# Attention scores: four heads side by side on 32 rows each, in four banks shared with queries and shifts

### What does this kernel compute?

```python
q = x @ wq; k = ctx @ wk; v = ctx @ wv      # 16 heads of 32
logits = (q * 32 ** -0.5) @ k.T + mask      # per head, 154 keys
weights = softmax(logits)
x = x + (weights @ v) @ wo
```

### What was edited?

The four heads of a quad are now scored in one go (`quad`), step by step through four banks: 2, 3, 4 and 5. The fifth unit (`rest`) takes bank 1 for quad 0 (and in the last group), otherwise bank 4. Banks 2 and 3 (and 1) are also those of queries, shifts and transposes, so queries, shifts and turns of the next group get waits for scores that are read out (`before`, `drained`), and quads 2 and 3 wait on `qm_free`. Quad 0 and its rest move from the head of a group's body to the end of the body before, between the output projections. The order of the other parts is new as well, on TensorE and on ScalarE. VectorE and GpSimd are untouched.

```diff
@@ -511,14 +511,20 @@
 
         def score_bank(q, j, last):
 
-            return bank[(4, 5, 2, 3)[(5 * q + j) % 4] if last else 4 + j % 2]
+            return bank[(2, 3, 4, 5, 1 if q == 0 or last else 4)[j]]
 
         def out_bank(t):
 
             return bank[(5, 6, 7, 0)[t]]
 
         def pe_att(pe, layer):
-            def turn(g, tiles):
+            def drained(G, units):
+                if layer == 0:
+                    pe.wait_ge(sem("a_ev"), at(ATT, "a_ev", G, units + 2))
+                else:
+                    pe.wait_ge(sem("p_done"), at(ATT, "p_done", G, units))
+
+            def turn(g, tiles, before=None):
 
                 G = layer * GROUPS + g
                 for t in tiles:
@@ -526,30 +532,34 @@
                     pe.wait_ge(sem("a_te"), at(ATT, "a_te", G, t + 1))
                     if t == 1:
                         pe.wait_ge(sem("o_free"), at(ATT, "o_free", G, 2))
+                    if t == 0 and before is not None:
+                        drained(before, 5)
                     for c in range(C):
                         mm = pe.transpose(bank[1 - t % 2][:, P * c:P * c + P], xn[:, t, c::C], ident[:])
                     mm.then_inc(sem("a_tp"), 1)
 
-            def queries(g, q, chunks=range(C)):
+            def queries(g, q, before=None):
                 G = layer * GROUPS + g
                 u = 6 * q
-                if chunks[0] == 0:
-                    if q == 0:
-                        pe.wait_ge(sem("a_te"), at(ATT, "a_te", G, GT + 2))
-                    pe.wait_ge(sem("qm_free"), at(ATT, "qm_free", G, u + 1))
-                for c in chunks:
+                if q == 0:
+                    pe.wait_ge(sem("a_te"), at(ATT, "a_te", G, GT + 2))
+                pe.wait_ge(sem("qm_free"), at(ATT, "qm_free", G, u + 1))
+                if before is not None and q in (0, 2):
+                    drained(before, (6, None, 16)[q])
+                for c in range(C):
                     mm = pe.matmul(qm(u)[:], wq[:, c, P * q:P * q + P], xnT[:, c, :], start=(c == 0),
                                    stop=(c == C - 1), skip_group_check=True)
-                if chunks[-1] == C - 1:
-                    mm.then_inc(sem("qm_done"), 1)
-
-            def shifts(g, b, q):
+                mm.then_inc(sem("qm_done"), 1)
+
+            def shifts(g, b, q, before=None):
 
                 G = layer * GROUPS + g
                 pe.wait_ge(sem("a_qh"), at(ATT, "a_qh", G, q + 1))
                 for t in range(GT + 1):
                     u = 6 * q + 1 + t
                     pe.wait_ge(sem("qm_free"), at(ATT, "qm_free", G, u + 1))
+                    if before is not None and (q, t) in ((0, 0), (1, 1), (1, 2), (2, 0)):
+                        drained(before, {(0, 0): 7, (1, 1): 11, (1, 2): 12, (2, 0): 17}[q, t])
                     o = qm(u)
                     if t < GT:
                         mm = pe.matmul(o[:], qh[:, q, P * t:P * t + P], kh[:, b, q, 0:4 * KA], start=True, stop=True)
@@ -567,23 +577,18 @@
                                       ident[:])
                 mm.then_inc(sem("a_mt"), 1)
 
-            def drained(G, units):
-                if layer == 0:
-                    pe.wait_ge(sem("a_ev"), at(ATT, "a_ev", G, units + 2))
+            def quad(g, b, q, n=None, last=False):
+
+                G = layer * GROUPS + g
+                if q == 0:
+                    pe.wait_ge(sem("a_mh"), at(ATT, "a_mh", G, 1))
+                    pe.wait_ge(sem("o_free"), at(ATT, "o_free", G, 3))
+                    drained(G, 0)
                 else:
-                    pe.wait_ge(sem("p_done"), at(ATT, "p_done", G, units))
-
-            def pair(g, b, q, i, last=False):
-
-                G = layer * GROUPS + g
-                if i == 0:
-                    pe.wait_ge(sem("qm_free"), at(ATT, "qm_free", G, 6 * q + 5))
-                    if q == 0:
-                        pe.wait_ge(sem("a_mh"), at(ATT, "a_mh", G, 1))
-                        pe.wait_ge(sem("o_free"), at(ATT, "o_free", G, 3))
-                first = 5 * q + 2 * i
-                drained(G, max(first - 2, 0) if last else first)
-                heads = [(j, slice(DH * j, DH * j + DH), slice(KA * j, KA * j + KA)) for j in (2 * i, 2 * i + 1)]
+                    drained(G, 5 * q - 1 if q == 1 or last else 5 * q)
+                if n is not None and q >= 2:
+                    pe.wait_ge(sem("qm_free"), at(ATT, "qm_free", layer * GROUPS + n, 10 if q == 2 else 14))
+                heads = [(j, slice(DH * j, DH * j + DH), slice(KA * j, KA * j + KA)) for j in range(4)]
                 for j, rows, cols in heads:
                     pe.matmul(score_bank(q, j, last)[:], kh[rows, b, q, cols], qh[rows, q, :], start=True, stop=False)
                 for j, rows, cols in heads:
@@ -597,7 +602,10 @@
             def rest(g, b, q, last=False):
 
                 G = layer * GROUPS + g
-                drained(G, 5 * q + 1 if last else 5 * q + 3)
+                if last:
+                    drained(G, 5 * q)
+                elif q > 0:
+                    drained(G, 5 * q + 3)
                 cols = slice(4 * KA, QK)
                 o = score_bank(q, 4, last)
                 pe.matmul(o[:], kh[:, b, q, cols], qh[:, q, :], start=True, stop=False)
@@ -672,46 +680,36 @@
                     queries(g, q)
                     shifts(g, b, q)
                 turn_max(g)
+                quad(g, b, 0)
+                rest(g, b, 0)
 
             def body(g, b, n, bn_, nn):
-                more = n is not None
-                pair(g, b, 0, 0, not more)
-                if more:
-                    turn(n, (0, 1))
-                pair(g, b, 0, 1, not more)
-                if more:
+                G = layer * GROUPS + g
+                if n is None:
+                    for q in range(1, QUADS):
+                        quad(g, b, q, last=True)
+                        rest(g, b, q, last=True)
+                        values(g, b, q - 1)
+                    values(g, b, QUADS - 1)
+                else:
+                    turn(n, (0, 1), G)
+                    quad(g, b, 1)
                     turn(n, (2, 3))
-                rest(g, b, 0, not more)
-                if more:
-                    queries(n, 0, (0, 1))
-                pair(g, b, 1, 0, not more)
-                if more:
-                    queries(n, 0, (2, 3))
-                pair(g, b, 1, 1, not more)
-                if more:
-                    shifts(n, bn_, 0)
-                rest(g, b, 1, not more)
-                values(g, b, 0)
-                pair(g, b, 2, 0, not more)
-                if more:
+                    queries(n, 0, G)
+                    values(g, b, 0)
+                    rest(g, b, 1)
+                    shifts(n, bn_, 0, G)
                     queries(n, 1)
-                pair(g, b, 2, 1, not more)
-                if more:
-                    shifts(n, bn_, 1)
-                rest(g, b, 2, not more)
-                values(g, b, 1)
-                pair(g, b, 3, 0, not more)
-                if more:
-                    queries(n, 2, (0, 1))
-                pair(g, b, 3, 1, not more)
-                if more:
-                    queries(n, 2, (2, 3))
-                rest(g, b, 3, not more)
-                values(g, b, 2)
-                if more:
-                    shifts(n, bn_, 2)
-                values(g, b, 3)
-                if more:
+                    quad(g, b, 2, n)
+                    values(g, b, 1)
+                    rest(g, b, 2)
+                    shifts(n, bn_, 1, G)
+                    quad(g, b, 3, n)
+                    values(g, b, 2)
+                    rest(g, b, 3)
+                    queries(n, 2, G)
+                    shifts(n, bn_, 2, G)
+                    values(g, b, 3)
                     queries(n, 3)
                     shifts(n, bn_, 3)
                 spread_sums(g)
@@ -719,11 +717,15 @@
                 project_high(g, 1)
                 project_low(g, 0)
                 project_low(g, 1)
-                if more:
+                if n is not None:
                     turn_max(n)
-                for t in (2, 3):
-                    project_high(g, t)
-                    project_low(g, t)
+                project_high(g, 2)
+                project_low(g, 2)
+                if n is not None:
+                    quad(n, bn_, 0)
+                    rest(n, bn_, 0)
+                project_high(g, 3)
+                project_low(g, 3)
             pipelined(pe, layer, ahead, body)
...
@@ -778,42 +780,48 @@
                 for q in range(QUADS):
                     high_queries(g, q)
                 high_shift(g)
+                exps(g, 0, range(5))
 
             def body(g, b, n, bn_, nn):
                 G = layer * GROUPS + g
                 more = n is not None
-                exps(g, 0, (0, 1), not more)
+                last = not more
                 if more:
```

(42 more changed lines are left out.)

### What did one profiled run look like?

The page is one execution under the profiler, slowest core; times in us unless marked ns, Lnnn a source line. Parts: engine busy times, 40 slices in busy tenths (PEclk is TensorE's granted clock), DMA queues, the critical chain, the costliest instruction groups (busy, mean ns, idle before and its releaser), DMA issues.

```text
span 2066.2 us, 25963 instructions
## 1 busy us (share of the span) xinstructions
PE 1793.3 (87%) x7070; PEld 937.9 (45%) x7071; DVE 1262.2 (61%) x2693; ACT 825.8 (40%) x1550; POOL 720.5 (35%) x656
## 2 busy tenths in 40 slices
PE   5599999999976579999998689999999986599997
PEld 3245445554543434444444345445554445444443
DVE  5757676776552889999996545544555334634343
ACT  3054455445543855445453323343333443211110
POOL 2154355435544026666667131212212014411111
PEclk8789999999997579999999889999999997599999
DMA  5110110100001289000001000000000006422220
GB/s 162 41 29 16 37 30 14 31 17 10 7 10 40 75 308 371 2 0 0 0 0 41 6 0 1 1 0 1 1 1 0 1 1 273 152 79 73 83 83 28
DMA packets 57215, 104.56 MB, mean 51 GB/s; under 512 B 14382, under 2 KB 18478, under 8 KB 55216
## 3 DMA queue, kind: packets, MB, share of 16 engines
q1 hardware_dynamic: 51456, 86.75, 12.8%
q0 software_dynamic: 5680, 16.85, 2.1%
HBM read 51.60 MB, written 53.82 MB: 51 GB/s over the span
## 4 chain that ended last, share of the span: by engine, by line
PE 64%; DVE 12%; issue 11%; POOL 6%; ACT 5%; DMA 0%; DVEq 0%; ACTq 0%; POOLq 0%; SPq 0%
PE bank L541 10%; PE bank L1569 7%; PE bank L1585 4%; PE bank L1144 3%; DVE mtmp L880 3%; PE bank L629 3%; PE bank L621 3%; PE bank L588 3%; PE bank L625 2%; PE bank L655 2%; PE bank L656 2%; PE bank L665 2%; PE bank L1162 2%; PE bank L1128 2%; PE bank L558 2%
## 5 line engine op out<-in xcount | busy, mean ns | idle before, releaser
L541 PE MATMUL bank<-xnT,wq 128*128 128x512 f32 x512 | 250.3, 624 | 4.3 <-DVE mtmp L880 1.5
L353 POOL TENSOR_TENSOR probs<-probs,mk_a 128x512 f32<-128x512 f32 x128 | 162.8, 1298 | 178.9 <-ACT probs L756 178.8
L541 PEld LDWEIGHTS bank<-xnT,wq 128*128 128x128 f32 x512 | 92.7, 195 | 124.0 <-issue 112.5
L1569 PE MATMUL bank<-w_in,mxT 128*128 x312 | 142.6, 600 | 2.2 <-DVE mxT L1635 2.2
L378 POOL TENSOR_TENSOR rcl<-rc,rch 128x256 fp32r<-128x256 f32 x32 | 23.3, 729 | 343.6 <-ACT rch L822 343.6
L621 PE MATMUL bank<-probs,va 128*32 128x512 f32 x512 | 126.8, 613 | 11.5 <-ACT probs L765 9.8
L758 ACT ACTIVATE probs<-bank 128x512 f32<-128x512 f32 x160 | 87.8, 597 | 115.2 <-PE bank L594 87.0
L856 DVE SCALAR_TENSOR_TENSOR ql<-bank,bq,qh 128x512 fp32r<-128x512 f32 x32 | 24.0, 751 | 175.9 <-ACT qh L741 174.9
L1302 DVE MATCH_REPLACE8 Wk<-m,Wk 128x512 f32<-128x512 f32 x192 | 128.3, 676 | 0.0
L756 ACT ACTIVATE probs<-bank 128x512 f32<-128x512 f32 x160 | 88.3, 596 | 92.9 <-PE bank L594 81.9
L625 PE MATMUL bank<-probs,one_a 128*32 128x512 f32 x512 | 125.0, 613 | 0.0
(11 more groups left out here) (253 smaller groups left out, 3925.6 us busy)
## 6 DMA issues: line engine op xcount, KB each, us to landing
sorted_tokens<-lb SPq DMA_DIRECT2D x3, 8514.0 KB, 48.5
x_res<-sorted_tokens SPq DMA_DIRECT2D x39, 258.0 KB, 2.7
sorted_tokens<-lb SPq DMA_DIRECT2D x1, 8772.0 KB, 57.7
x_res<-in_x SPq DMA_DIRECT2D x8, 1024.0 KB, 5.3
w_in<-in_w_in SPq DMA_DIRECT2D x8, 1024.0 KB, 15.1
w_down<-in_w_down SPq DMA_DIRECT2D x8, 512.0 KB, 15.7
mk_t<-in_mask SPq DMA_DIRECT2D x8, 308.0 KB, 3.0
wk<-in_wk SPq DMA_DIRECT2D x2, 1024.0 KB, 9.2
```

Of the source, the lines that this page charges most:

```text
L353: pool.tensor_tensor(pr[:, u % 10, :], pr[:, u % 10, :], (mk_a if j < 4 else mk_b)[:], ALU.add)\
L541: mm = pe.matmul(qm(u)[:], wq[:, c, P * q:P * q + P], xnT[:, c, :], start=(c == 0), stop=(c == C - 1), skip_group_check=True)
L1569: mm = pe.matmul(bank[2 + j][:], txT[:, j, P * c:P * c + P], w_in_sb[:, bass.ds(e * (C * D) + c * D, D)], start=(c == 0), stop=(c == C - 1))
```

### How fast was the old version?

| | before |
|---|---|
| time, median of 3 | 2066.71 us |
| profiled execution: time, span | 2068.03 us, 2066.2 us |
| TensorE busy over the span | 1793.3 us (87%) |
| VectorE, ScalarE, GpSimd busy | 1262.2, 825.8, 720.5 us |
| layer 0, 100 to 500 us: TensorE, VectorE, ScalarE, GpSimd busy | 370.53, 269.48, 205.33, 192.87 us |
| layer 1, 1300 to 1400 us: the same | 96.81, 50.19, 39.05, 18.30 us |
| layer 1, 1400 to 1500 us: the same | 98.16, 52.77, 37.46, 21.18 us |
| granted TensorE clock: 100 to 500 us, 1300 to 1600 us | 0.96, 1.00 of full |

### What was expected?

TensorE was taken to set the pace of both attention layers: 2066.7 - 64 (quads) + 35 (layer 0 waits) + 8 (layer 1 waits) - 10 (old waits gone) = about 2036 us. Predicted 2038 us, range 2012 to 2064.

### Faster or slower?

New time over old: 1.0081, so slower.

| | before | changed |
|---|---|---|
| time, median of 8 runs | 2067.34 us (2065.72 to 2068.43) | 2085.11 us (2074.47 to 2088.17) |
| ratio, 95% interval | | 1.0081 [1.0069, 1.0092] |
| profiled execution: time, span | 2068.03, 2066.2 us | 2088.17, 2086.4 us |
| TensorE busy over the span | 1793.3 us | 1748.4 us |

What follows compares the result with a forecast made beforehand.

Steps and rivals of the forecast that it cites:

- Four heads on four row strips take 1.2 us instead of 2.22: Score quads, both layers: some 1.0 us saved per quad, 64 us over 4 quads, 8 groups and 2 layers.
- the feared way to 2095 us: Score quads: four strips run no faster than two, 64 us stay, 33 us of waits come on top; chance of slower 0.10.
- Before quad 2 of layer 0 TensorE waits about 2 us, before quad 3 about 1.5 us: Layer 0, each group: quads 2 and 3 wait for VectorE to read shifts, about 2 and 1.5 us.
- Queries 2 and their shifts stand next to each other, and the copy between them lies open: Queries 2, both layers: TensorE waits for ScalarE's copy, about 0.9 us a time, about 1.5 us in layer 0.
- The three forecast waits: Layer 0, each group: about 2 us before quad 2, 1.5 us before quad 3, 1.5 us for the queries 2 copy.
- Some 10 us of old waits for that copy go in layer 0: Layer 0: of the old waits for ScalarE's query copy, up to 2.5 us each, some 10 us disappear.
- The added waits of a group were those three: Both layers: only waits before quad 2, quad 3 and after queries 2 were added, 35 us in layer 0, 8 in layer 1.
- A wait costs its own length: Whole sum: added waits entered as their time alone, 35 us in layer 0 and 8 us in layer 1, without a clock term.
- Layer 1 gives nearly all of the gain: Layer 1: nearly all of the gain lies here, since it hardly waits for VectorE; added waits 8 us.
- 64 / 2 saved: Layer 0: its half of the 64 us of matmul time that the quads were to save in two layers.
- 35 added: Layer 0: new TensorE waits over seven groups, some 35 us.

### Why was the prediction wrong?

The main cause of the 17.8 us more: in layer 0 the new order makes TensorE wait 6.9 us more in every group, above all 2.0 us before the scores of quad 3 and 1.8 us before the values product of quad 2 (values 2). The wait before quad 3 also drops its clock to 1.2 GHz, which costs another 2.8 us. Together that exceeds the 4.6 us of matmul time that a group saves. With layer 0 put back to the old order and layer 1 left as changed, the kernel took 2051.19 us, against 2085.11 us as changed and 2067.88 us before: layer 0 lost 33.9 us and layer 1 gained 16.7 us. The account of six groups of layer 0, worked out from the windows: matmul work 27.7 us less (390.99 to 363.3 us, the latter from the kernel with the wait before quad 3 filled, less its filling), low clock 17.0 us more, idle time 41.5 us more; the sum, 30.8 us, is the measured 450.7 - 419.9 us.

Runs took away two of these parts, the wait before values 2 and the fall of the clock at quad 3. With the wait before values 2 removed and the one before quad 3 filled with unread matmuls, the kernel took 2056.28 us, 28.8 us less than as changed. The length of the wait before quad 3 itself, and the waits before queries 0, queries 1 and a transpose, were taken away by no run: their shares are read from the trace.

Step by step:

- *Four heads on four row strips take 1.2 us instead of 2.22.* Right in its size: 1.13 us. TensorE's busy time in layer 1 fell by 4.6 us a group at full clock, where 4.0 were forecast, so four strips ran no slower than two, and the feared way to 2095 us did not come about. (Its own sum, 2066.7 + 33, is 2100 us.) That the four heads must share each step is not the reason: with the heads two by two, one pair directly behind the other, a quad took 1.15 us.
- *Before quad 2 of layer 0 TensorE waits about 2 us, before quad 3 about 1.5 us.* The mechanism was right, the sizes were off. The first wait is 0.25 us, since a whole query is eight records and takes 3.7 us, where I took the 2 us of a half query for cover. The second is 1.98 us.
- *Queries 2 and their shifts stand next to each other, and the copy between them lies open.* Right in kind: 0.85 us in layer 1, where 0.9 us were forecast, but about 0.8 us in layer 0 too, where 1.5 us were put. The three forecast waits make 3.1 us a group in layer 0, not 5.0.
- *Some 10 us of old waits for that copy go in layer 0.* Wrong: the wait before the last shifts, 2.5 us before, is 2.6 us after. The order around the last queries and the reciprocals was not changed.
- *The added waits of a group were those three.* This is the step that failed. Four more were in the diff and not in the sum. In ScalarE's order the fifth masked exponential of quad 2 stands behind two score copies of quad 3, so values 2 waits 1.8 us a group in layer 0; with that one exponential moved forward the kernel took 2061.03 us, 24 us less. Queries 0 now follow the last transposes with nothing between, and wait about 1.2 us a group for ScalarE's copy of them in both layers. Queries 1 wait 0.65 us more in layer 0, and the second of the first two blocks of transposes 0.5 us more in both layers. I had read TensorE's order for each wait that is written in it, and not the orders of ScalarE for what each release stands behind.
- *A wait costs its own length.* This failed as well. The clock had no term in the sum, and it is 2.8 us a group. With eight unread matmuls in the wait before quad 3 the kernel did more work and took 2067.63 us, 17.5 us less. With the same eight matmuls ahead of quad 2, where TensorE hardly waits, it took 2096.88 us, 11.8 us more. The clock was at half from 516.3 to 523.1 us, behind a wait of 1.98 us that ended at 515.9 us and before the next one, 1.78 us, began at 517.7 us. So the second wait does not start the fall. What it adds is open: with it removed, the clock fell at quad 3 in three groups of seven and not in all. The Trainium skill, "TensorE: Matmul & The Clock Gate", section "HAM oscillation — how this bites in real kernels", describes a loop in which the wait for a DMA in each pass, some 3 to 5 us, throttles TensorE again each time. This trace agrees in kind, with a fall at quad 3 in each of seven groups, but here the wait is for VectorE and of 2.0 us.
- *Layer 1 gives nearly all of the gain.* Right in its sign and place, 16.7 us instead of some 24 us. The unseen wait before queries 0, 0.54 us before quad 3 and 0.5 us before a transpose ate the difference.

So layer 1 was 7 us off, and layer 0, forecast at 7 us less (64 / 2 saved, 35 added, 10 given back), came out at 34 us more.

### What carries over to other kernels?

When an engine's order is made anew, read the order of every engine that releases it: for each wait, list what its releaser does just before. An exponential that stood behind two copies in ScalarE's list cost 24 us here, and moving one line mended it. On TensorE price a wait above its length: here one of 2.0 us a group brought 2.8 us of lower clock with it. A run with the idle time filled by unread matmuls, and a control with the same matmuls elsewhere, separates the two. And where two layers share code but not their loads, test the change in each alone: here one layer gained 16.7 us and hid it behind the other's 33.9 us.

### What did the runs show of the hardware that was not expected?

- Matmuls on different row strips overlapped although the later steps of another pair stood between them in the program: with heads two by two a quad took 1.15 us, as long as four side by side (1.13 us). The Trainium skill, "TensorE: Matmul & The Clock Gate", section "The mechanism", has matmuls start and end strictly in program order. This trace, by its four first steps within 0.52 us, does not bear that out for different row strips, and the measurement decides. It gives start times and not the order in which the matmuls reached the engine, so the reason stays open.
- The same wait can lower the clock in one group and not in the next: with the wait before values 2 removed, 1.97 us before quad 3 was followed by a quad at full speed at 424.88 us and one at half clock at 495.86 us. It fits this that single runs of the changed kernel spread over 13.7 us where those of the kernel before spread over 2.7 us, and that its fastest run, 2074.47 us, has the highest granted clock, 0.927 against 0.916 to 0.920 of the others.
- Adding TensorE work made the kernel faster: eight unread matmuls a group in place of a wait took it from 2085.11 to 2067.63 us.
